# Attention output scaled in its transposed form, with row sums sent through DRAM

**Trace summary.** One profiled execution on the slowest core, in us unless ns is written; L12 is line 12 of the kernel. 1 busy time (PEld: TensorE's weight loads), 2 busy tenths in 40 slices (PEclk: granted clock), 3 DMA queues, 4 the chain that ended last, 5 costly groups with the idle time before them and its releaser, 6 DMA issues. The chain is left out here.

```text
span 1887.5 us, 32058 instructions
## 1 busy us (share of the span) xinstructions
PE 1783.4 (94%) x10553; PEld 1099.0 (58%) x10554; DVE 1310.6 (69%) x3400; ACT 1124.3 (60%) x2292; POOL 842.8 (45%) x923
## 2 busy tenths in 40 slices
PE   6999999999966899999999999999899999999997
PEld 3666666777742355555555555555456666667775
DVE  4777777566648577777777777778277777756664
ACT  5777776125424667777777777777677777631111
POOL 1111100777746665555555555551011111147776
PEclk9999999999978899999999999999999999999999
DMA  2324341999943333333333333333122434259996
GB/s 89 119 86 142 96 132 51 266 257 262 259 90 91 100 90 103 103 98 106 104 97 103 106 102 100 95 91 92 46 87 73 141 99 130 76 151 264 262 267 139
DMA packets 192303, 243.72 MB, mean 129 GB/s; under 512 B 17575, under 2 KB 159623, under 8 KB 192142
## 3 DMA queue, kind: packets, MB, share of 16 engines
q1 hardware_dynamic: 166030, 202.36, 35.7%
q0 software_dynamic: 24576, 37.77, 10.5%
q10 hardware_dynamic: 1536, 1.58, 0.2%
HBM read 126.65 MB, written 63.86 MB: 101 GB/s over the span
## 5 line engine op out<-in xcount | busy, mean ns | idle before, releaser
L1422 DVE TENSOR_REDUCE a_smax<-a_p_ring 128x1 f32<-128x512 f32 (+2 forms) x768 | 354.8, 505 | 133.3 <-PE a_p_ring L1513 127.9
L1318 ACT ACTIVATE a_probs<-a_p_ring 128x512 f32<-128x512 f32 x640 | 368.4, 608 | 107.4 <-PE a_p_ring L1525 106.0
L1513 PE MATMUL a_p_ring<-p_ks,p_qs 100*128 100x512 bf16 (+3 forms) x1024 | 245.1, 305 | 17.2 <-ACT a_smaxT L1355 5.6
L1525 PE MATMUL a_p_ring<-p_qs,p_ks 103*128 103x512 bf16 (+3 forms) x1024 | 242.7, 304 | 7.8 <-ACT a_probs L1318 6.3
L51 POOL TENSOR_TENSOR f_rstd<-f_mv,eps 128x4 f32<-128x4 f32 x31 | 14.5, 469 | 505.1 <-DVE f_mv L45 502.8
L693 ACT ACTIVATE e_silu<-e_p_up 128x176 f32<-128x176 f32 x128 | 40.6, 317 | 309.6 <-PE e_p_up L785 309.6
L531 PE MATMUL f_p_up<-f_xnT,ws1T 128*128 128x512 f32 x384 | 184.6, 603 | 0.3 <-ACT f_xnT L305 0.3
L531 PE MATMUL f_p_up<-f_xnT,ws3T 128*128 128x512 f32 x384 | 180.5, 592 | 0.0
L573 PE MATMUL f_p_z<-ws2T,f_hidden 128*128 128x256 f32 (+1 forms) x768 | 179.4, 383 | 1.0 <-DVE f_hidden L403 1.0
L138 POOL DMA_INDIRECT h_got<-rows,slot_token x128 | 125.7, 982 | 122.1 <-DVE slot_token L502 82.8
L1541 PE MATMUL a_p_out<-a_probs,p_v 128*32 128x512 f32 (+3 forms) x2048 | 177.3, 447 | 0.4 <-ACT a_probs L1318 0.4
(11 more groups left out here) (174 smaller groups left out, 3609.1 us busy)
## 6 DMA issues: line engine op xcount, KB each, us to landing
h_w<-w_in SPq DMA_DIRECT2D x128, 352.0 KB
p_qs<-a_parts SPq DMA_DIRECT2D x192, 128.0 KB, 2.4
p_ks<-a_parts SPq DMA_DIRECT2D x192, 128.0 KB, 2.4
h_w<-w_in SPq DMA_DIRECT2D x128, 176.0 KB
rows<-first_row SPq DMA_DIRECT2D x16, 640.0 KB, 6.4
rows<-f_row SPq DMA_DIRECT2D x16, 640.0 KB, 6.4
x<-x_in SPq DMA_DIRECT2D x16, 512.0 KB, 5.4
acc<-x SPq DMA_DIRECT2D x16, 512.0 KB, 3.3
```

The lines of the kernel that those rows point to most:

```text
L1318: nc.scalar.activation(to[:], p_score[s][:], ACT.Exp, scale=SCALE).then_inc(score_free[s], 1)
L1422: ins = nc.vector.tensor_reduce(smax[:, t, 4 * g + h:4 * g + h + 1], p_score[s][:, at:at + length], AX.X, ALU.max)
L1513: ins = nc.tensor.matmul(p_score[s][:, at:at + length], qs[1 - u][0:SR + MASK, 4 * g + h, t * P:(t + 1) * P], ks[1 - u][0:SR + MASK, 4 * g ...
L1525: ins = nc.tensor.matmul(p_score[s][:, at:at + length], ks[u][0:SR + MASK + TOP, 4 * g + h, t * P:(t + 1) * P], qs[u][0:SR + MASK + TOP, 4 ...
```

**Starting point.**

| | before |
|---|---|
| median of 3 runs | 1889.62 us (1889.52 to 1889.9) |
| span of the profiled execution | 1887.5 us |
| PE busy over the span | 1783.4 us (94%) |
| VectorE busy | 1310.6 us (69%) |
| ScalarE busy | 1124.3 us (60%) |
| GpSimd busy | 842.8 us (45%) |
| DMA traffic | 243.72 MB, mean 129 GB/s |
| transposes of OUT (L1552), whole run | 256, median 273 ns each, pipelined |

**Reference program.**

```python
q = (x @ wq).reshape(B, T, H, D)
lat = x @ w_down
k = (lat @ wk_up).reshape(B, T, H, D)
v = (lat @ wv_up).reshape(B, T, H, D)
...
scores = jnp.einsum('bqhd,bkhd->bhqk', q, k) * scale
scores = jnp.where(allowed[None, None], scores, jnp.finfo(scores.dtype).min)
attn = jax.nn.softmax(scores, axis=-1)
out = jnp.einsum('bhqk,bkhd->bqhd', attn, v).reshape(B, T, E)
return out @ wo
```

**Patch.** OUT and AT go away, and with them `rsum` and `attn`. The 16 values of a head now lie on even rows of V's 32 columns and the sum on row 1. MOVE packs the values of a quad by DMA into `numerators` (64 partitions) and writes the four rows of sums to DRAM. For each half of the heads SUMS reads eight rows of sums back as 64 partitions x 64, RECIP takes the reciprocals on VectorE and stores them to DRAM, SPREAD reads them back, each row onto 16 partitions, and MUL multiplies `numerators` by them into `attnT`. GpSimd also clears the semaphores of the first layer, so that there are enough for the new ones.

```diff
-TAIL = [(0.11, ("OUT", QUADS - 1)), (0.25, ("AT", 0)), (0.30, ("AT", 1)), (0.44, ("WO", 0)), (0.53, ("WO", 1))]
+FIRST_SUMS = [(0.68, ("SUMS", 0)), (0.74, ("RECIP", 0)), (0.80, ("SPREAD", 0)), (0.88, ("MUL", 0))]
+TAIL = [(0.06, ("SUMS", 1)), (0.12, ("RECIP", 1)), (0.18, ("SPREAD", 1)), (0.25, ("MUL", 1)),
+        (0.44, ("WO", 0)), (0.53, ("WO", 1))]
...
         steps += banks_of("S2", g, "A")
         if g > first:
-            steps += [("PV", g - 1, "C")]
+            steps += [("PV", g - 1, "C"), ("MOVE", g - 1)]
         steps += banks_of("S2", g, "B") + [("PV", g, "A")]
-        if g > first:
-            steps += [("OUT", g - 1)]
         steps += banks_of("S2", g, "C") + [("PV", g, "B")]
-    return steps + [("PV", last - 1, "C")]
+    return steps + [("PV", last - 1, "C"), ("MOVE", last - 1)]
...
-            nc.vector.memset(pre.v[u][:, :, :, HD:HD + 1], 1.0)
+            nc.vector.memset(pre.v[u][:, :, :, 1:2], 1.0)
...
+        def half_of(step, b):
+
+            half = step[1]
+            return half, b - half, 2 * (b - half) + half
...
+                        elif step[0] == "MOVE":
+                            g = step[1]
+                            sp.wait_ge(outT_ready, QUADS * b + g + 1)
+                            wait_count(sp, attnT_ready, 2 * b + g // 2 - 1)
+                            sp.dma_start(numerators[g % 2 * (P // 2):(g % 2 + 1) * (P // 2), g // 2, :],
+                                         outT[g % OUT_BANKS][0:P:2, :]).then_inc(outT_moved[g % OUT_BANKS], 16)
+                            sp.dma_start(dram.sums[4 * g:4 * g + 4, :],
+                                         outT[g % OUT_BANKS][1:P:HP, :]).then_inc(outT_moved[g % OUT_BANKS], 16)
+                        elif step[0] == "SUMS":
+                            half, of, before = half_of(step, b)
+                            for n in range(OUT_BANKS):
+                                sp.wait_ge(outT_moved[n], 32 * before + 32)
+                            sp.dma_start(sums[half * P // 2:(half + 1) * P // 2, :],
+                                         dram.sums_by_part[half]).then_inc(sums_loaded[half], 16)
+                        elif step[0] == "RECIP":
+                            half, of, before = half_of(step, b)
+                            sp.wait_ge(recips_ready, before + 1)
+                            wait_count(sp, attnT_ready, before - 1)
+                            sp.dma_start(dram.recips_by_part[half],
+                                         recips[half * P // 2:(half + 1) * P // 2, :]).then_inc(recips_stored, 16)
+                        elif step[0] == "SPREAD":
+                            half, of, before = half_of(step, b)
+                            sp.wait_ge(recips_stored, 16 * before + 16)
+                            sp.dma_start(attnT[:, half, :], dram.recips_spread[half]).then_inc(spread_loaded[half], 16)
...
+                            wait_count(act, outT_moved[step[1] % OUT_BANKS], 32 * (2 * b + step[1] // 2))
                             act.wait_ge(quad_done, QUADS * b + step[1] + 1)
                             nc.scalar.copy(outT[step[1] % OUT_BANKS][:], p_out[step[1] % OUT_BANKS][:]
...
-                                ins = nc.scalar.copy(v[1 - u][:, 2 * step[1] + s, :, 0:HD],
+                                ins = nc.scalar.copy(v[1 - u][:, 2 * step[1] + s, :, 0:HP:2],
...
-                        elif kind == "OUT":
-                            g = step[1]
-                            out = p_misc[m][:].rearrange("p (t h c) -> p t h c", t=NT, h=4)
-                            dve.wait_ge(misc_ready[m], use + 1)
-                            nc.vector.reciprocal(rsum[:], out[:, :, :, HD])
-                            dve.drain()
-                            nc.vector.tensor_tensor(
...
+                        elif kind == "RECIP":
+                            half, of, before = half_of(step, b)
+                            rows = slice(half * P // 2, (half + 1) * P // 2)
+                            dve.wait_ge(sums_loaded[half], 16 * of + 16)
+                            nc.vector.reciprocal(recips[rows, :], sums[rows, :]).then_inc(recips_ready, 1)
+                        elif kind == "MUL":
+                            half, of, before = half_of(step, b)
+                            dve.wait_ge(spread_loaded[half], 16 * of + 16)
+                            nc.vector.tensor_tensor(attnT[:, half, :], numerators[:, half, :], attnT[:, half, :],
+                                                    ALU.mult).then_inc(attnT_ready, 1)
...
                             if step[1] == 0:
-                                wait_read(("AT", 1))
+                                pe.wait_ge(attnT_ready, 2 * b)
...
+    dram.sums, recips = scratch("sums", [H, T]), scratch("recips", [H, T])
+    by_part = "(f h) (s i) -> f (h s) i"
+    dram.sums_by_part = dram.sums.rearrange(by_part, f=2, i=SEG)
+    dram.recips_by_part = recips.rearrange(by_part, f=2, i=SEG)
+    dram.recips_spread = [recips[half * H // 2:(half + 1) * H // 2, :].unsqueeze(1).to_broadcast([H // 2, HD, T])
+                          for half in range(2)]
```

More of the change, by code:

```diff
@@ L78, with ranges_of @@
     pass
+def ranges_of(semaphores):
+    numbers = sorted(s.num for s in semaphores)
+    starts = [n for n in numbers if n - 1 not in numbers]
+    ends = [n + 1 for n in numbers if n + 1 not in numbers]
+    return [range(a, b) for a, b in zip(starts, ends)]
 def open_arrivals(nc, ctx):
@@ L105, in open_handover @@
     to = Handover()
+    to.retired = []
     to.x_loaded, to.x_rounds = arrivals.x_loaded, layer * B // XR
@@ L116, in open_handover @@
     to.rows_stored = [ctx.enter_context(nc.semaphore(f"{tag}_rows_stored{u}")) for u in range(2)]
+    to.retired += to.acc_stored + to.rows_stored
     return to
@@ L169, in sem @@
         def sem(name):
-            return ctx.enter_context(nc.semaphore(f"{tag}_{name}"))
+            to.retired.append(ctx.enter_context(nc.semaphore(f"{tag}_{name}")))
+            return to.retired[-1]
         ws1T, ws3T, ws2T, shared_loaded = to.ws1T, to.ws3T, to.ws2T, to.shared_loaded
@@ L843 @@
 PAGE = 64
+SEG = T * H // P
 SCALE = HD ** -0.5
@@ L896, in quads_probs @@
         if g > first:
-            steps += [("PV", g - 1, "C")]
+            steps += [("PV", g - 1, "C"), ("MOVE", g - 1)]
         steps += banks_of("S2", g, "B") + [("PV", g, "A")]
-        if g > first:
-            steps += [("OUT", g - 1)]
         steps += banks_of("S2", g, "C") + [("PV", g, "B")]
-    return steps + [("PV", last - 1, "C")]
+    return steps + [("PV", last - 1, "C"), ("MOVE", last - 1)]
 OUTPUTS = quads_probs(0, QUADS)
-SHARE = {"S1": 6, "S2": 6, "PV": 4, "OUT": 2, "NEG": 0, "MAX": 1}
+SHARE = {"S1": 6, "S2": 6, "PV": 4, "MOVE": 0, "NEG": 0, "MAX": 1}
 def steps_of(placed):
@@ L931 @@
 ENTERING = PROJECT + NEXT_INPUT
-FULL_TURN = with_stacks(place(OUTPUTS, VALUES + TAIL + ENTERING + MAXIMA + LATE_MAXIMA))
+FULL_TURN = with_stacks(place(OUTPUTS, VALUES + TAIL + FIRST_SUMS + ENTERING + MAXIMA + LATE_MAXIMA))
 def of_batch(b, steps):
@@ L974, in with_stack @@
     return out[:at + 1] + [("STACK", half)] + out[at + 1:]
-SECOND_SCORES = place(quads_probs(2, QUADS), VALUES + ENTERING + MAXIMA + [(0.06, ("OUT", 1))])
+SECOND_SCORES = place(quads_probs(2, QUADS), VALUES + ENTERING + MAXIMA
+                      + [(0.10, ("SUMS", 0)), (0.20, ("RECIP", 0)), (0.30, ("SPREAD", 0)), (0.45, ("MUL", 0))])
 SECOND_SCORES = with_stack(1, SECOND_SCORES)
@@ L982 @@
          + [(b, FULL_TURN) for b in range(1, B - 3)]
-         + [(B - 3, with_stacks(place(OUTPUTS, VALUES + TAIL + PROJECT + MAXIMA + LATE_MAXIMA))),
-            (B - 2, place(OUTPUTS, VALUES + TAIL + MAXIMA + LATE_MAXIMA)),
-            (B - 1, place(OUTPUTS, TAIL + LATE_MAXIMA + NEXT_STAGE)),
+         + [(B - 3, with_stacks(place(OUTPUTS, VALUES + TAIL + FIRST_SUMS + PROJECT + MAXIMA + LATE_MAXIMA))),
+            (B - 2, place(OUTPUTS, VALUES + TAIL + FIRST_SUMS + MAXIMA + LATE_MAXIMA)),
+            (B - 1, place(OUTPUTS, TAIL + FIRST_SUMS + LATE_MAXIMA + NEXT_STAGE)),
             (B, steps_of(TAIL))])
-MISC_STEPS = {"XT", "Q", "LAT", "K", "V", "OUT", "AT", "WO", "MAX"}
+MISC_STEPS = {"XT", "Q", "LAT", "K", "V", "WO", "MAX"}
 class Rotation:
@@ L1076, in set_up_attention, with attention @@
         for u in range(2):
-            nc.vector.memset(pre.v[u][:, :, :, HD:HD + 1], 1.0)
-def attention(nc, w, dram, src, dst, tag, pre, arrivals):
+            nc.vector.memset(pre.v[u][:, :, :, 1:2], 1.0)
+def attention(nc, w, dram, src, dst, tag, pre, arrivals, retired):
     with ExitStack() as ctx:
@@ L1106, in attention @@
         outT = [sb(f"outT{n}", [P, T]) for n in range(OUT_BANKS)]
-        rsum = sb("rsum", [P, NT, 4])
-        attn = sb("attn", [P, NT, D])
+        numerators = sb("numerators", [P, DC, T])
+        sums, recips = sb("sums", [P, SEG]), sb("recips", [P, SEG])
         attnT = sb("attnT", [P, DC, T])
@@ L1132, in attention @@
```

(14 more changed lines are left out.)

**After the run.** The kernel now needs 7.1% more time.

The changed kernel took 2021.02 us in the median (2014.59 to 2029.29, 4 runs), against 1889.57 us before in the same comparison: a ratio of 1.0706, with a 95% interval of 1.0691 to 1.0721. That is 131.5 us slower, and above the forecast range of 1855 to 1925 us. The profiled execution of after has a span of 2027.5 us, that of before 1887.5, so the traces have 140 us to explain.

The account below looks back on a forecast made before the run. The prediction took TensorE to bound the kernel where the change acts: 1889.6 - 58 (transposes) + 68 (idle in turns) + 5 (last batch), about 1904 us. It put the likeliest case at 1895 us, range 1855 to 1925.

Parts of the forecast that it names:

- the price of these stands: Attention turns: VectorE's waits leave TensorE idle 3 us for one half and 1.5 for the other; 15 turns x 4.5 = 68 us.
- TensorE bounds the attention: Attention: TensorE busy 98.13 of 100 us, VectorE and ScalarE at 73 and 75, waiting for its banks and getting a little lighter.
- The transposes are worth 0.6 us a set: Attention: six sets of four transposes a batch removed from TensorE's path, gaining 3.6 us a turn, 58 us in all.
- Two landings of 2.4 us: Second half's moves and sums, behind the second stack: sums there at about 919.5, VectorE at RECIP from 913, standing about 6 us.
- The first half costs 1.5 us of TensorE a turn: First half of the heads, its moves queued behind the first stack: 1.5 us of TensorE idle a turn.
- store and spread: Chain between RECIP and MUL: storing the reciprocals and spreading them takes 6 us more, and MUL stands again.
- Six ring banks cover 3 to 4 us of a stand: Score banks: while VectorE stands about 6 us, six banks let TensorE run on for 3 to 4; called the softest number.
- The last batch costs 5 us more: End of the attention: no other work hides the last batch's chain of transfers, adding 5 us.

**Why the prediction was wrong.**

The main cause of the 131.5 us is that VectorE, which works in program order, stands at the reciprocals and at the product until a chain of dependent transfers has landed, and meanwhile frees no score banks for TensorE. With both waits taken from VectorE and every transfer and every operation kept, the kernel took 1875.6 us instead of 2021.0; with nothing changed but the places of these steps in the turn it took 1892.9.

The step that failed is the price of these stands. The forecast put them at 4.5 us of TensorE a turn (a turn is one batch), 3 for the second half of the heads and 1.5 for the first. Against the run without waits a turn was 9.4 us longer (55.0 against 45.6, means of twelve turns). The steps one by one:

- **TensorE bounds the attention, and VectorE and ScalarE wait for it.** Right for the kernel before, where a turn of 47.1 us had 46.2 us of TensorE in it. VectorE did not get lighter, as the forecast had it: 35.3 us busy in a turn before, 35.4 after.
- **The transposes are worth 0.6 us a set, 58 us in all.** This term was mis-sized. The 0.6 us are from the first start to the last end of four pipelined matmuls, and the next ones start inside them: a set began at 903.77 us and the matmul behind it at 904.21, so 0.44 us of TensorE's stream, which was there to be read in the trace of before. Without waits TensorE's busy time fell from 46.19 to 43.89 us a turn, 0.38 us a set, or 37 us over 96 sets. The page "Perfetto Trace Analysis" of the Trainium skill, section "Identifying the Most-Contended Engine", says that matmul busy time is no good measure of how close a kernel is to roofline, because pipelined instructions look smaller in the trace. Here the length in the trace misled the other way: 0.61 us were shown where the set took 0.44 of the stream.
- **Two landings of 2.4 us put the second half's sums 14.4 us behind the start of the second stack (the DMAs that copy this half's Q and K), and VectorE stands 6 us, for 3 us of TensorE.** The chain and the stand were right, once they stood alone: with only the second half waiting, the reciprocal came 13.2 and 14.7 us behind the stack (872.03 to 885.22, 923.29 to 937.99) after stands of 6.0 and 7.7 us. Its price was not: that kernel took 1967.7 us, and its turns were 5.9 us longer than without waits. In the changed kernel the stand was 0.5 us, because the first half's stand had moved the turn on.
- **The first half costs 1.5 us of TensorE a turn.** No sum stood behind this figure, and it was the furthest off. The chain took 23.9 us from the issue of the first stack to the product; without VectorE's waits the engines need 16.3 us for the same stretch. In the turn read, VectorE stood 4.4 us at the reciprocal and 4.0 at the product. Summed link by link, as the forecast had done for the second half, the chain has the result and the residual issued ahead of the moves (1.3 us), and store and spread take 7.0 us (2.7 and 4.3), where 6 were put down. "DMA: Bandwidth & Descriptors" of the Trainium skill, section "Anatomy of one DMA — SWDGE (gpsimd) path", gives a fixed 2.0 us to a transfer on GpSimd's path whatever its size. On SyncE's path here the 16 KB reads of the sums landed in 2.1 us and the 16 KB stores in 1.7, so these small links cost some 2 us each; the spread, which writes 256 KB, took 4.3.
- **Six ring banks cover 3 to 4 us of a stand.** They only delay TensorE's stop. At the first stand TensorE did run on for 2.8 us (VectorE's last read of a bank ended at 875.56, TensorE's last matmul at 878.40). But this head start is not kept: the stretch from the product to the next first stack took 30.6 us with the stands and 29.6 without any, although TensorE had 18 matmuls fewer to do in it. So a stand goes into the turn for the most part. Over twelve turns of the changed kernel 131.0 us of VectorE's stands made the turns 112.5 us longer than without waits; with the second half alone waiting, 90.8 us made them 70.9 longer. That VectorE comes back to a backlog of score tiles and frees banks for TensorE one by one fits these numbers, but no run shows it by itself.
- **The clock** was not in the sum. During and after the stands it was granted at 0.66 to 0.92 of full in 5 us windows, and TensorE's busy time rose by 3.6 us a turn above that of the run without waits (47.49 against 43.89). That looked like a cost of its own and was mostly not one. With 24 additional score matmuls a turn placed in the first half's stands, a single run took 2013.4 us: the clock of a turn rose from 0.94 to 0.97, and a turn took 54.2 us instead of 55.0. Up to the product the clock made little difference there (24.2 us at 1.00, 24.6 at 0.93, means of six); behind it the turn took 28.7 to 29.8 us at 1.00 and 30.6 to 30.9 at 0.94. So the low clock is at most some 1.3 us of the 9.4 a turn.
- **The last batch costs 5 us more.** Also mis-sized. The stretch from the thirteenth turn to the second layer grew by 40.8 us (95.7 to 136.5), 14.3 us of it one wait of the last output matmuls; without VectorE's waits it took 100.7, so some 36 of the 40.8 are the stands. In the last turns less other work stands between the steps, and their places, fractions of the turn's list, come sooner in time. With the steps at later places the full turns were 18.4 us shorter than before over twelve, and this stretch alone, 24.0 us longer than before, ate that up. This is why even the well-placed form did not get ahead.

The sum by what was measured, against the kernel before: 12 turns x 7.8 us = 93, last turns and drain 41, and 6 at the two ends, 140 us between the profiled executions. The forecast had a gain of 58 us where 37 were to be had, a loss of 4.5 us a turn where it was 10.1 (7.8 us of growth and the 2.3 us that the transposes gave), and 5 us for an end that cost many times that. All three terms erred to the same side, and the range, whose upper end lay 21 us above the sum, had no room for it.

**What to carry to other kernels.**

Add up the whole latency of a chain of dependent DMAs, with the issues that stand ahead of it in its queue, and compare it with the time the waiting engine needs to get to the place. What is missing went into the turn by about four fifths here, and the ring of banks postponed it without paying for it. Do it for every occurrence separately, the last iterations above all, where the same fraction of a shorter list is a shorter time. What a pipelined matmul is worth is the distance from its start to the start of the next, not its length in the row.

**What the runs showed that was not expected.**

The product of two SBUF tiles on VectorE took 0.69 us when GpSimd was idle and up to 1.8 us when it was at work on its own two-input operations. In the timeline of the changed kernel:

```profile
908.62 1.27 POOL L1311 TENSOR_TENSOR a_qk<-a_qk,p_cos 128x512 f32<-128x512 f32 x1
908.84 1.60 DVE L1510 TENSOR_TENSOR a_attnT<-a_numerators,a_attnT 128x512 f32<-128x512 f32 x1 [1.10 <-DMA a_attnT<-recips]
910.03 1.53 POOL L1313 TENSOR_TENSOR a_qk<-a_qk,a_swapped 128x512 f32<-128x512 f32 x1
```

VectorE's operation starts at 908.84 and ends at 910.44, 0.55 us after GpSimd's ended at 909.89, and GpSimd's next one in turn took 1.53 us instead of 1.27. The product of before read one of its operands from PSUM, half the elements, and took 0.42 us. "SBUF — State Buffer" of the Trainium skill, section "Who interferes with whom", says that a VectorE instruction with two SBUF inputs contends with a GpSimd instruction that reads SBUF; these rows agree. It is 0.7 to 0.9 us a turn, present also in the two runs that came out near the time of before (products of 1.6 and 1.4 us), and so no part of the main cause.
